# Edge products of a graph network: the sum over 16 products moves from VectorE to TensorE, and operands of the attention move to PSUM

### What is the reference?

```python
h = relu(layernorm(x))
q, k, v = h @ Wq, h @ Wk, h @ Wv                     # 4 heads of 8
scores = (q[dst] * k[src]).sum(-1) / sqrt(8)         # per edge and head
e = exp(scores - segment_max(scores, dst)[dst])
x = x + h + (segment_sum(e * v[src], dst) / segment_sum(e, dst)) @ Wo

h = relu(layernorm(x))
R = relu(edge_weight[:, None] * w1 + b1) @ w2 + b2   # (edges, 384), hidden size 64
Y = spherical_harmonics(edge_attr_3)                 # (edges, 9)
# per edge: an 8x0e + 8x1o message, each output channel u a sum over
# the input channels v of R[u, v, k] * (w3j, Y[dst], h[src])
msg = tensor_product(R, Y, h[src])                   # (edges, 32)
x = x + h_sum_by_dst(msg)
```

### What was edited?

In the tensor-product layer the radial weights take 512 columns per slot instead of 384 (the last 128 are a copy), laid out by operand and then by output in runs of 8, so that one VectorE instruction multiplies three slots (1,536 products); ScalarE writes one more copy of operands. VectorE then adds only 3, 2 or 3 of the 16 layers of products to others in place (`fold`), and TensorE adds the remaining 13 or 14 in PSUM with fp32 matmuls by the identity, 192 columns each, between the radial matmuls (`sums`). TensorE's loop covers 36 slots (six groups of six) instead of two chunks, its stacks have two slots instead of three, ScalarE reads the sums from PSUM, and the loads of the gather indices are issued from ScalarE's queue at the first group of a chunk instead of from SyncE's. In the attention layer the spread flags with the scanned queries, the decay factors and a second copy of the weights lie in PSUM; the scan of the queries runs in place.

```diff
+FOLDS = (3, 2, 3) * PACKS
...
-        same_c, pen_c = sb("same_c", [P, D, T1]), sb("pen_c", [P, HEADS, T1])
-        qseed, qrun = sb("qseed", [P, D, T1]), sb("qrun", [P, D, T1])
...
+        qseed = sb("qseed", [P, D, T1])
+
+        psQ, psD = (ctx.enter_context(nc.psum_tensor(n, [P, 2048], FP32)) for n in ("psQ", "psD"))
+        qrun = psQ[:, 0:D * T1].rearrange("p (c t) -> p c t", t=T1)
+        weight = psQ[:, WEIGHT_AT:WEIGHT_AT + HEADS * T].rearrange("p (h t) -> p h t", t=T)
+        decay_c = psD[:, 0:SUMS * T1].rearrange("p (c t) -> p c t", t=T1)
...
-                        nc.scalar.activation(same_c[:, :, :], spread_front(same[:, :], D), ACT.Copy).then_inc(spread_ready, 1)
+                        nc.scalar.activation(qrun, spread_front(same[:, :], D), ACT.Copy).then_inc(spread_ready, 1)
...
+                        nc.scalar.activation(weight, rel[:, :, :], ACT.Exp).then_inc(exps_ready, 1)
...
-                        step(v.tensor_tensor_scan(flat(qrun), flat(same_c), flat(qseed), 0.0, ALU.mult, ALU.add))
+                        step(v.tensor_tensor_scan(flat(qrun), flat(qrun), flat(qseed), 0.0, ALU.mult, ALU.add))
+                        step(v.tensor_copy(qseed[:, :, 0], qrun[:, :, T]))
...
-                                             ev[:, :, DH:HC, 1:T1].to_broadcast([P, HEADS, DH, T]), ALU.mult))
+                                             weight.rearrange("p h (o t) -> p h o t", o=1).to_broadcast([P, HEADS, DH, T]), ALU.mult))
...
+        stack = sb("stack", [P, 2, 2 * HALF], FP16)
+        capped = sb("capped", [P, 2, 2 * HALF], FP16)
+        whigh, wlow = sb("whigh", [P, RAD], FP16), sb("wlow", [P, RAD], FP16)
...
+        ops = [sb(f"ops{b}", [P, T, KINDS, JC]) for b in range(2)]
...
+        prod = [sb(f"prod{r}", [P, SIX * KINDS, JC, VU]) for r in range(2)]
...
-                        if not last:
-                            sp.wait_ge(feat_here[b], i * (16 * T) + 16 * T)
-                            load_src(b, i * (2 * T) + (b + 2) * T)
...
+                def radial(i, g):
+
+
+                    pack, slot = g // GPP, g // GPP % 2
+                    if g % GPP == 0:
+                        pe.wait_ge(stacked[slot], (i + pack // 2) * 96 + 192)
+                    pe.wait_ge(prod_done, 1 * (i * (2 * GPP) + g) + 1)
                     for t in range(TRI):
-                        at = ((g - g0) * TRI + t) * P
-                        nc.tensor.matmul(psR[:, g % 2, t, 0:384], stack[:, h, at:at + P], whigh[:, :], start=True, stop=False)
-                        last_mm = nc.tensor.matmul(psR[:, g % 2, t, 0:384], capped[:, h, at:at + P], wlow[:, :], start=False, stop=True)
+                        at = ((g % GPP) * TRI + t) * P
+                        nc.tensor.matmul(psR[:, g % 2, t, :], stack[:, slot, at:at + P], whigh[:, :], start=True, stop=False)
+                        last_mm = nc.tensor.matmul(psR[:, g % 2, t, :], capped[:, slot, at:at + P], wlow[:, :], start=False, stop=True)
                     last_mm.then_inc(radial_ready, 1)
...
+
+                def sums(i, s):
+
+                    r, q = s % 2, i * (2 * SPP) + s
+                    pe.wait_ge(sum_free, q + 1)
+                    pe.wait_ge(prod_done, q * 2 + 4)
+                    order = [j for j in range(FOLDS[s], JC) if not JC // 2 <= j < JC // 2 + FOLDS[s]]
+                    for n, j in enumerate(order):
+                        nc.tensor.matmul(psS[:, r, 0:GC].rearrange("p (x u) -> p x u", u=VU), ident[:, :], prod[r][:, :, j, :], start=(n == 0), stop=False)
+                    pe.wait_ge(prod_ready, q + 1)
+                    for j in range(FOLDS[s]):
+                        last_mm = nc.tensor.matmul(psS[:, r, 0:GC].rearrange("p (x u) -> p x u", u=VU), ident[:, :], prod[r][:, :, j, :], start=False, stop=(j == FOLDS[s] - 1))
+                    last_mm.then_inc(sum_ready, 1)
...
+                    for s in range(2 * SPP):
+                        for g in (2 * s + 2, 2 * s + 3):
+                            if not last or g < 2 * GPP:
+                                radial(i, g)
+                        sums(i, s)
+                with pe.Fori(0, TWO_PACKS - 1) as i:
+                    body(i, False)
+                body(TWO_PACKS - 1, True)
...
                     act.wait_ge(ops_free, c + 1)
-                    nc.scalar.activation(ops[b][:, :, 0:VU], feat[b][:, :, 0:VU], ACT.Copy).then_inc(ops_copied, 1)
...
-                    nc.scalar.activation(ops[b][:, :, JC:JC + VU], ops[b][:, :, 2 * JC + VU:3 * JC], ACT.Copy, scale=-1.0).then_inc(turned_copied, 1)
-                    nc.scalar.activation(ops[b][:, :, 2 * JC:2 * JC + VU], ops[b][:, :, JC + VU:2 * JC], ACT.Copy).then_inc(turned_copied, 1)
+                    nc.scalar.activation(ops[b][:, :, 0, VU:JC], ops[b][:, :, 1, VU:JC], ACT.Copy).then_inc(turned_copied, 1)
+                    nc.scalar.activation(ops[b][:, :, 2, 0:VU], ops[b][:, :, 3, VU:JC], ACT.Copy, scale=-1.0).then_inc(turned_copied, 1)
+                    nc.scalar.activation(ops[b][:, :, 3, 0:VU], ops[b][:, :, 2, VU:JC], ACT.Copy).then_inc(turned_copied, 1)
 
...
-                                                 total[(b * SPC + s) % 2][:, :], ACT.Copy, scale=scales[:, 2:3]).then_inc(sum_free, 1)
+                                                 psS[:, (b * SPC + s) % 2, 0:GC], ACT.Copy, scale=scales[:, 2:3]).then_inc(sum_free, 1)
+                            if s == 0 and not last:
+                                act.dma_start(src_i[b][:, :], sources[:, bass.ds(at + 2 * T, T)]).then_inc(src_loaded[b], 16)
...
-                            if s == 1 and more:
-                                scalars(1 - b, c + 1)
...
+                            if s == 5 and more:
+                                scalars(1 - b, c + 1)
...
+                for w in (whigh, wlow):
+                    step(v.tensor_copy(w[:, 384:RAD], w[:, 256:384]))
...
+                        vec.wait_ge(turned_copied, c * 3 + 3)
                     for half in range(2):
                         g = 2 * s + half
-                        ts = slice(g * TRI, (g + 1) * TRI)
                         vec.wait_ge(radial_ready, c * GPC + g + 1)
-                        to = prod[r][:, :, :].rearrange("p (t c) j -> p t c j", c=COLS)[:, half * TRI:(half + 1) * TRI, :, :]
-                        for lo, n, frm in ((0, 2 * VU, 0), (2 * VU, VU, 256), (3 * VU, VU, 256)):
-                            x = max(0, lo // VU - 1)
-                            if s == 0 and half == 0 and x == 1:
-                                vec.wait_ge(turned_copied, c * 2 + 2)
-                            v.tensor_tensor(to[:, :, lo:lo + n, :], psR[:, g % 2, :, frm:frm + n * JC].rearrange("p t (u j) -> p t u j", j=JC),
-                                            ops[b][:, ts, x * JC:(x + 1) * JC].rearrange("p t (o j) -> p t o j", o=1).to_broadcast([P, TRI, n, JC]),
-                                            ALU.mult).then_inc(prod_done, 1)
-
-                def add_up(b, c, s):
+                        v.tensor_tensor(prod[r][:, half * TRI * KINDS:(half + 1) * TRI * KINDS, :, :],
+                                        psR[:, g % 2, :, :].rearrange("p t (x j u) -> p (t x) j u", j=JC, u=VU),
+                                        ops[b][:, g * TRI:(g + 1) * TRI, :, :].rearrange("p t x (j o) -> p (t x) j o", o=1).to_broadcast([P, TRI * KINDS, JC, VU]),
+                                        ALU.mult).then_inc(prod_done, 1)
+
+                def fold(b, c, s):
 
                     r, q = (b * SPC + s) % 2, c * SPC + s
-                    vec.wait_ge(prod_done, q * 6 + 12)
-                    v.tensor_reduce(total[r][:, :], prod[r][:, :, :], axis=AX.X, op=ALU.add).then_inc(sum_ready, 1)
+                    vec.wait_ge(prod_done, q * 2 + 4)
+                    v.tensor_tensor(prod[r][:, :, 0:FOLDS[s], :], prod[r][:, :, 0:FOLDS[s], :], prod[r][:, :, JC // 2:JC // 2 + FOLDS[s], :], ALU.add).then_inc(prod_ready, 1)
 
                 def finish(step, b, c, n):
 
...
-                            add_up(b, c, s)
+                            fold(b, c, s)
```

More of the change, by code:

```diff
@@ L57 @@
 GPC = T // TRI
+GPP = GPC // PACKS
+TWO_PACKS = CHUNKS * PACKS // 2
 SPC = T // SIX
+SPP = SPC // PACKS
 ROWW = 128
@@ L66 @@
 STATE = 40
+WEIGHT_AT = 1792
 HC = DH + 1
@@ L72 @@
 COLS = 32
+KINDS = COLS // VU
+RAD = COLS * JC
+FOLDS = (3, 2, 3) * PACKS
 BIG = 1.0e30
@@ L402, in attention @@
         pen = sb("pen", [P, T1])
-        same_c, pen_c = sb("same_c", [P, D, T1]), sb("pen_c", [P, HEADS, T1])
-        qseed, qrun = sb("qseed", [P, D, T1]), sb("qrun", [P, D, T1])
+        pen_c = sb("pen_c", [P, HEADS, T1])
+        qseed = sb("qseed", [P, D, T1])
[3 more added lines that the diff above has]
+        decay_c = psD[:, 0:SUMS * T1].rearrange("p (c t) -> p c t", t=T1)
         qk = sb("qk", [P, HEADS, T, DH])
@@ L408, in attention @@
         rel = sb("rel", [P, HEADS, T])
-        decay_c = sb("decay_c", [P, SUMS, T1])
```

(80 more changed lines are left out.)

7 lines of the change are left out of this document (removed).

### What did one profiled run look like?

One profiled execution on the slowest core, in us unless ns is written; L12 is line 12 of the kernel. 1 busy time (PEld: TensorE's weight loads), 2 busy tenths in 40 slices (PEclk: granted clock), 3 DMA queues, 4 the chain that ended last, 5 costly groups with the idle time before them and its releaser, 6 DMA issues. The chain is left out here.

```text
span 10263.8 us, 43206 instructions
## 1 busy us (share of the span) xinstructions
PE 2090.7 (20%) x6486; PEld 857.1 (8%) x6486; DVE 6568.7 (64%) x6829; ACT 1917.4 (19%) x1824; POOL 7526.4 (73%) x6677
## 2 busy tenths in 40 slices
PE   1000000000000000000134444434344444434441
PEld 0000000000000000000011111111111111111110
DVE  3223332332233233323389999999999999999994
ACT  0111211121111112111012222222222222222220
POOL 6777777777777777777677777777777777777763
PEclk6555555555555555555556565665656566565655
DMA  6111111111111111111223333333333333333320
GB/s 255 43 51 54 55 51 51 54 55 51 51 55 55 51 55 55 51 51 49 55 67 76 76 76 76 76 76 76 76 76 76 76 76 76 76 76 75 75 72 26
DMA packets 417129, 692.59 MB, mean 67 GB/s; under 512 B 170350, under 2 KB 247902, under 8 KB 405070
## 3 DMA queue, kind: packets, MB, share of 16 engines
q1 hardware_dynamic: 182440, 358.34, 12.8%
q0 software_dynamic: 213216, 166.16, 8.4%
q10 hardware_dynamic: 21318, 166.78, 4.0%
HBM read 345.81 MB, written 190.98 MB: 52 GB/s over the span
## 5 line engine op out<-in xcount | busy, mean ns | idle before, releaser
L900 POOL DMA_INDIRECT feat<-scratch_h,src x3132 | 3537.4, 1129 | 1407.6 <-issue 937.7
L472 POOL DMA_INDIRECT kv<-scratch_kv,src_i x3132 | 3581.8, 1144 | 967.9 <-issue 954.2
L917 PE MATMUL psR<-whigh,stack 128*128 128x384 f16 x3132 | 1602.4, 512 | 3004.1 <-DVE prod L1161 2987.5
L1161 DVE TENSOR_TENSOR prod<-psR,ops 128x384 f32<-128x384 f32 (+1 forms) x3132 | 1917.0, 685 | 34.2 <-ACT red L1007 34.1
L577 DVE TENSOR_TENSOR qk<-qrun,kv 128x1728 f32<-128x1728 f32 x58 | 184.8, 3186 | 2587.0 <-DMA kv<-scratch_kv,src_i 2587.0
L1169 DVE TENSOR_REDUCE total<-prod 128x192 f32<-128x3072 f32 x522 | 1746.8, 3346 | 2.2
L918 PE MATMUL psR<-wlow,capped 128*128 128x384 f16 x3132 | 1598.6, 510 | 0.0
L688 PE MATMUL psA<-ident,tail 128*36 128x128 f32 x3 | 0.8, 414 | 4719.7 <-DVEq L713 4719.7
L1007 ACT ACTIVATE red<-total,scales 128x192 f32<-128x192 f32 x522 | 237.2, 455 | 3409.2 <-DVE total L1169 3409.2
L917 PEld LDWEIGHTS psR<-whigh,stack 128*128 128x128 f16 x3132 | 419.4, 134 | 3870.8 <-DVE prod L1161 3471.5
L498 ACT ACTIVATE decay_c<-decay 128x1980 f32<-128x1980 f32 x58 | 109.0, 1880 | 3231.7 <-DVEq L588 3231.7
(11 more groups left out here) (242 smaller groups left out, 2869.1 us busy)
## 6 DMA issues: line engine op xcount, KB each, us to landing
units<-in_wT SPq DMA_DIRECT2D x348, 288.0 KB, 4.7
scratch_state<-out ACTq DMA_DIRECT2D x58, 1080.0 KB
scratch_qexp<-zeros ACTq DMA_DIRECT2D x32, 1566.0 KB, 43.6
kv<-scratch_kv,src_i POOLq DMA_INDIRECT x3132
qin<-scratch_qexp SPq DMA_DIRECT2D x58, 864.0 KB, 4.5
feat<-scratch_h,src POOLq DMA_INDIRECT x3132
stack<-high SPq DMA_DIRECT2D x348, 144.0 KB
stack<-low SPq DMA_DIRECT2D x348, 144.0 KB
```

The lines of the kernel that those rows point to most:

```text
L472: nc.gpsimd.indirect_dma_start(kv[b][:, t, :], None, a["kv"], bass.IndirectOffsetOnAxis(ap=src_i[b][:, t:t + 1].bitcast(U32), axis=0)).the ...
L900: nc.gpsimd.indirect_dma_start(feat[b][:, t, :], None, a["h2"], bass.IndirectOffsetOnAxis(ap=src_i[b][:, t:t + 1].bitcast(U32), axis=0)).t ...
L917: nc.tensor.matmul(psR[:, g % 2, t, 0:384], stack[:, h, at:at + P], whigh[:, :], start=True, stop=False)
L1161: v.tensor_tensor(to[:, :, lo:lo + n, :], psR[:, g % 2, :, frm:frm + n * JC].rearrange("p t (u j) -> p t u j", j=JC), ops[b][:, ts, x * JC ...
```

### How fast was the old version?

| what | value |
|---|---|
| median of three runs | 10259.02 us (10255.44 to 10262.32) |
| profiled execution: its time, its span | 10265.6 us, 10263.8 us |
| busy over the span: VectorE, GpSimd, TensorE, ScalarE | 64%, 73%, 20%, 19% |
| attention gathers (L472), 3,132 | 1144 ns mean; 967.9 us idle before them, 954.2 us of it issue, at most 0.3 us at a time |
| tensor-product gathers (L900): idle before them | 1407.6 us: 937.7 us issue, 469.9 us (55 times) for the load of their indices |
| VectorE, 7000 to 7400 us | busy 399.32 us; 42 of the sums by 16 (nine are one chunk) |
| GpSimd, TensorE, ScalarE, same 400 us | busy 284.88, 166.21, 88.11 us; granted TensorE clock 0.62 |
| fp16 matmuls of 384 columns around 7001 us | start 0.32 us apart, clock 0.50 |
| granted clock, 114 to 117 us and 134 to 140 us | 0.50 and 0.82 (fp32 transposes and projections in both) |
| fp32 matmul of 384 columns (L309), 25 in the program | recorded as 50 instructions |

### Faster or slower?

The edit saved 10.2% of the run time.

The kernel with the change takes 9211.0 us (median of 8 runs, 9198.76 to 9224.41) against 10258.5 us: a ratio of 0.898, 95% interval 0.897 to 0.899. The profiled execution spans 9204.5 us, 1059.3 us less than before.

What follows compares the result with a forecast made beforehand. The prediction took GpSimd's gathers to bound the attention half and, after the change, the product half too, in place of VectorE. Sum: 10259 - 600 (attention) - 406 (product) = 9253 us; predicted 9250 us, range 9110 to 9560 us.

Steps and rivals of the forecast that it cites:

- Step 1: Attention half: PSUM operands for four long VectorE instructions stop them stretching GpSimd's gathers, giving about 600 us back.
- Step 2: Product half: VectorE falls from 85.7 to 58 us per chunk, GpSimd limits at 78.7 us; 406 us gained.
- Step 3: Product half: TensorE's sums and radial matmuls take 6.8 us per six slots at the higher clock, against GpSimd's 8.7.
- The way to a slower kernel: Product half: clock stays low, TensorE needs 123 us per chunk, kernel ends near 11800 us; chance of slower 0.06.
- The forecast of the clock: TensorE, product half: long unbroken bursts should hold the higher clock, as the clock rose in the prologue.
- The attention term: Attention half: about 600 us saved by gathers no longer stretched beside VectorE, out of 640 us over 3,132 gathers.
- the product term: Product half: of 28 us per chunk taken off VectorE only 7 are kept, 58 x 7 = 406 us saved.

### Why was the prediction right?

**The main cause.** The kernel became 10.2% faster because GpSimd's gathers set the time of both halves once the change is in, and they are held up less: in the attention half each became 0.20 us shorter (1144 to 946 ns, 619 us in all), and in the product half they no longer wait behind a saturated VectorE (gathers and the idle time before them 4945 to 4559 us, 386 us). With the attention part alone the kernel saved 588 us, with the product part alone 462 us, on a chip where the kernel before took 10232 us.

**Step 1, the attention half: gathers run back to back and four long VectorE instructions stretch them.** Right, 619 us where 600 was predicted. In the kernel before, 229 of the 3,132 attention gathers end 0.75 to 0.77 us (medians) behind one of these four instructions; they hold 619 of the 625 us by which all attention gathers exceed 0.944 us. In the changed kernel that excess is 6 us. The cause is the place of the inputs: when only the output of the multiplication of queries and keys was put in PSUM, the gather beside it still took 3.81 us and the time did not move (ratio 0.9999); when the queries lay in PSUM as an input, that gather took 0.95 us and the kernel saved 98 us, while the scan that read two SBUF inputs and wrote PSUM still held its gather for 3.73 us. The other three instructions were moved only together, with the attention part of the change.

The Trainium skill, "SBUF — State Buffer", section "SBUF: two separate sides", says that VectorE and GpSimd share one pair of SBUF ports under an exclusive lock, which a VectorE instruction with two SBUF inputs takes, though only against a GpSimd instruction that reads SBUF. The traces agree: the gathers, which take their indices from SBUF, needed 3.03 to 4.34 us in one chunk before beside two SBUF inputs and 0.94 to 0.95 us beside one SBUF and one PSUM input, and each stretched one ends those 0.75 to 0.77 us after VectorE's instruction.

**Step 2, the product half: VectorE needs 58 us per chunk, the gathers 78.7, so GpSimd takes over.** Right, the gathers take 78.6 us. VectorE was freed of a sum of 3.35 us per six slots, 30 us per chunk, gained an addition of 0.685 us (0.55 was predicted), and its multiplications fell from 3.67 to 3.42 us (3.3 was predicted). It is now busy for 303 of 400 us, about 60 us per chunk against 85.7 before. Of these 26 us only 7 per chunk reached the time; VectorE now waits 944 us for gathered rows. When half of these gathers were left out, the kernel fell to 8253 us and a chunk to 62.3 us, which shows that nothing else held the 78.6.

The new addition again reads two inputs from SBUF. It was expected to lengthen the gathers by 1.5 us per chunk; they grew by 16 ns each, 0.9 us per chunk, with all effects of the change together. In the trace, 129 product gathers end 0.82 us behind an addition and exceed 0.944 us by 192 us in all, but other instructions with two SBUF inputs often stand just before it, so that its own share stays open. What the prediction passed over is that its 1.129 us per gather already held such stretches: they were 581 us over the product half before and are 629 us now.

**Step 3, TensorE fits beside the gathers: 6.8 us per six slots at the higher clock, against GpSimd's 8.7.** Right in the outcome. With half the gathers left out TensorE was busy all the time at a granted clock of 1.00 and took 62.3 / 9 = 6.9 us per six slots. In the changed kernel it waits once per chunk (57 times, 788 us) for an addition that VectorE reaches only after its own wait for rows, and the mean granted clock is 0.91. The way to a slower kernel, a clock that stays at 1.2 GHz and 123 us per chunk, did not occur: the clock had read 0.62 when TensorE was busy for 166 of 400 us in short bursts, and read 0.91 at 327 of 400 us. The forecast of the clock rested on little, a rise from 0.50 to 0.82 in the first 140 us of the kernel, where TensorE was busy for 3.08 of 6 us; that it came out is in part luck.

**The term that was left out.** After the last gather the kernel must still work through the slots that VectorE has left, and store them. GpSimd waited 163 us there before and 110 us now. Two things changed: before, VectorE had 16 of its groups of six slots left and began one every 8.9 us; now it has 13 left and begins one every 6.5 us. Speed alone does not explain it, since with half the gathers left out VectorE is as fast (6.7 us), but 20 groups are left and the wait is 156 us. The 53 us are not in the sum. The attention term was 19 us too small and the product term 20 us too large, so these two errors cancelled by luck. Together the three make the measured gain 52 us larger than predicted in the profiled executions; between the medians it is 42 us (9253 predicted, 9211 measured), and the profiled execution before was 7 us above its median, the one after 5 us below.

**The queue of the index loads was rightly given no term.** GpSimd waited 470 us for indices before and 19 us after, which looks like a gain. With the loads issued from SyncE's queue again the kernel took 0.8961 of the time before (0.8946 to 0.8976), no different from the whole change (0.8968 to 0.8988). VectorE, which the gathered rows feed, was busy for 399 of 400 us before, so these waits cost nothing.

### What carries over to other kernels?

Where gathers issued by GpSimd set the pace, look in the timeline at the gathers that are several times the shortest one and at what VectorE runs beside them; moving one input of those instructions to PSUM freed the gathers here (3.81 to 0.95 us), moving the output did not. When the saturated engine is relieved, the gain ends at the next engine's time per chunk, busy time plus issue: here 26 us were taken off VectorE and 7 were kept, and the 77 us that the gathers need could be read from the profile of before. Idle time that a profile lays to a late load can be worth nothing while another engine is full, as the 470 us here were.

The same remedy was not applied to the product half, where GpSimd is now the limit. An estimate from the numbers above: without any stretch a chunk's gathers would take 54 x (0.944 + 0.305) = 67.4 us and not 78.6, up to 629 us in all, and TensorE with 62.3 us would still fit. No run tried it.

### What did the runs show of the hardware that was not expected?

A stretched gather is not slowed in proportion to what VectorE does beside it: it ends a fixed time after VectorE's instruction. That time is 0.75 us behind the scans, 0.77 us behind the long multiplications and 0.82 us behind the additions of the product half (medians over 57 to 129 gathers each). So the stretch depends on when during the instruction the gather starts. The same multiplication of 3.19 us stretched its gather to 3.85 us (median) in the kernel before, and to 2.75 us on the other chip in the kernel with the product half changed alone, where the mean attention gather was 1133 and not 1144 ns.

The multiplication of queries and keys itself became faster with the queries in PSUM: 1.96 us against 3.19 us for 1,728 products, and it stayed at 3.18 us when only its output lay in PSUM. The multiplication by the weights, of the same size, did not (3.09 us before, 3.07 us with the weights in PSUM). The two differ in the order in which their operands are read; what makes the difference was not tested, and neither bears on the time here, since VectorE waits for the gathers in that half.

With half the gathers left out, TensorE ran fp32 identity matmuls of 192 columns and fp16 matmuls of 512 columns without a gap for 400 us, and the granted clock read 1.00 throughout. The weight loads before them, busy for 319 of these 400 us, did not show as idle time of the matmuls.
